# Row maxima of attention sent to the query tiles through DRAM, without a second query transposition

**Profiler page.** The page is one execution under the profiler, slowest core; times in us unless marked ns, Lnnn a source line. Parts: engine busy times, 40 slices in busy tenths (PEclk is TensorE's granted clock), DMA queues, the critical chain, the costliest instruction groups (busy, mean ns, idle before and its releaser), DMA issues.

```text
span 1057.8 us, 17367 instructions
## 1 busy us (share of the span) xinstructions
PE 952.7 (90%) x4894; PEld 526.4 (50%) x4895; DVE 700.5 (66%) x986; ACT 454.9 (43%) x650; POOL 672.0 (64%) x372
## 2 busy tenths in 40 slices
PE   4775697999989999999999999999999999998776
PEld 3554586778877777333333333333333333332666
DVE  5848764455536665576766676766767676777887
ACT  2541122222223222556555565656565555655221
POOL 2539168134530001688988898989889898988643
PEclk9988899899989999999999999999999999999888
DMA  6898435133351112321203110222112221114665
GB/s 213 227 270 287 150 130 184 55 109 109 121 155 43 40 41 55 90 71 36 70 27 100 45 60 30 64 87 58 49 35 69 76 64 30 60 46 118 184 189 155
DMA packets 140912, 105.82 MB, mean 100 GB/s; under 512 B 36672, under 2 KB 130880, under 8 KB 140352
## 3 DMA queue, kind: packets, MB, share of 16 engines
q1 hardware_dynamic: 124768, 75.52, 24.6%
q10 hardware_dynamic: 11360, 15.08, 4.2%
q0 software_dynamic: 4736, 14.68, 4.2%
HBM read 57.28 MB, written 41.94 MB: 94 GB/s over the span
## 4 chain that ended last, share of the span: by engine, by line
PE 66%; DVE 10%; issue 7%; DMA 7%; POOL 4%; ACT 3%; SPq 2%; ACTq 0%; POOLq 0%; DVEq 0%
PE ps L1256 21%; PE ps_s L1248 8%; PE ps_f L1239 8%; PE ps L1133 7%; PE ps_f L1112 6%; PE ps L1213 5%; POOL xd L486 3%; ACT big L704 3%; PE ps_s L1112 3%; DMA wrk<-yd 2%; PE ps L1208 2%; PE ps L1203 2%; DMA xt_in<-xd 2%; DMA kd<-wrk 2%; PE ps_f L1119 2%
## 5 line engine op out<-in xcount | busy, mean ns | idle before, releaser
L947 DVE TENSOR_REDUCE mpart<-ps_f 128x2 f32<-128x1024 f32 x256 | 301.8, 1219 | 143.0 <-PE ps_f L1239 121.6
L704 ACT ACTIVATE big<-ps_s 128x1024 f32<-128x1024 f32 x256 | 262.2, 1024 | 188.5 <-PE ps_s L1248 188.3
L529 POOL TENSOR_TENSOR big<-big 128x1024 f32<-128x1024 f32 x128 | 299.1, 2376 | 0.6
L1256 PE MATMUL ps<-big,mid 128*64 128x512 f32 x1032 | 278.3, 618 | 0.8 <-DVE wrk L813 0.6
L539 POOL TENSOR_TENSOR big<-big 128x1024 f32<-128x1024 f32 x64 | 151.2, 2363 | 64.0 <-ACT big L704 64.0
L1248 PE MATMUL ps_s<-QT_r,KT_r 64*128 64x512 f32 x512 | 117.2, 449 | 8.1 <-ACT big L704 8.1
L1239 PE MATMUL ps_f<-KT_r,QT_r 64*128 64x512 f32 x512 | 95.8, 445 | 2.9 <-DVE mpart L947 2.9
L1239 PEld LDWEIGHTS ps_f<-KT_r,QT_r 64*128 64x128 f32 x512 | 39.1, 184 | 107.7 <-DVE mpart L947 69.5
L1256 PEld LDWEIGHTS ps<-big,mid 128*64 128x64 f32 x1032 | 51.0, 134 | 77.6 <-issue 75.8
L1248 PEld LDWEIGHTS ps_s<-QT_r,KT_r 64*128 64x128 f32 x512 | 49.0, 184 | 80.3 <-issue 75.5
L1112 PE MATMUL ps_f<-big_r,xT_hi 128*128 x232 | 76.8, 412 | 0.0
(11 more groups left out here) (161 smaller groups left out, 1426.8 us busy)
## 6 DMA issues: line engine op xcount, KB each, us to landing
mid<-qd SPq DMA_DIRECT2D x36, 256.0 KB, 2.9
cd<-big SPq DMA_DIRECT2D x33, 256.0 KB, 2.1
qd<-wrk SPq DMA_DIRECT2D x16, 512.0 KB, 3.3
big<-cd SPq DMA_DIRECT2D x16, 512.0 KB, 5.7
yd<-wrk SPq DMA_DIRECT2D x55, 128.0 KB, 1.7
mid<-kd SPq DMA_DIRECT2D x20, 256.0 KB, 4.0
xt_in<-xd SPq DMA_DIRECT2D x39, 128.0 KB, 2.1
big<-L_ffn_expert_gate_up ACTq DMA_DIRECT2D x4, 1024.0 KB, 8.6
```

The costliest lines, as they stand in the source:

```text
L529: nc.gpsimd.tensor_tensor(o, o, probs[:, kt, :, :], ALU.add).then_inc(t_add, 1)
L704: nc.scalar.activation(probs[:, kt, :, :], ps_s[:, :].rearrange("p (h q) -> p h q", h=2), ACT.Exp, scale=SCALE).then_inc(t_e, 1)
L947: V.tensor_reduce(mpart[:, lu % 2, 4 * qt + 2 * e:4 * qt + 2 * e + 2], ps_f[e][:, :].rearrange("p (c k) -> p c k", c=2), AX.X, ALU.max).th ...
L1256: last = mm(ps_ctx[e * DV:(e + 1) * DV, :], v_nat[:, g2, kt, :], probs[:, kt, e, :], start=start, stop=stop)
```

**Starting point.**

| what | value |
|---|---|
| time, median of 3 | 1060.99 us (1060.53 to 1062.62) |
| profiled execution | 1059.72 us, span 1057.8 us |
| granted TensorE clock over the span | 0.968 |
| busy PE / DVE / ACT / POOL | 90% / 66% / 43% / 64% |
| PE busy, 640 to 740 us (attention) | 97.46 of 100 us, granted clock 1.00 |
| PE busy, 1000 to 1057 us (output) | 41.16 of 57 us, granted clock 0.88 |
| store of one MLP tile, issue to landing | 1.7 us (128 KB) |
| load of context rows, issue to landing | 5.7 us (512 KB) |

**Computes.**

```python
xn = layernorm(x)                                   # x: (2, 1024, 256) f32
q, k, v = split(xn @ W_attn)                        # 16 query heads, 4 key heads, d_k 16, d_v 64
q, k = rope(q), rope(k)
probs = softmax(einsum('bkgql,..', q, k) / 4)       # over 1024 keys
attn = (probs @ v).reshape(2, 1024, 1024) @ W_out + b_out
ffn = base_mlp(xn) + sum over the top 2 of 8 experts of w_e * expert_mlp_e(xn)
out = x + attn + ffn
```

**Patch.** The negated maxima no longer go into the natural query tile. VectorE writes them to a small tile and transposes it in 32 by 32 blocks; four DMAs store the pieces to a DRAM tile, and two DMAs load them as one row per head straight into row 48 (and 112) of the transposed query tile, which is now a ring of four slots that both passes use. T2 is gone. Pass one runs two matmuls in every step, ahead of `weighted`, instead of four in every second step behind it; the two maxima banks belong to key halves instead of heads. T1 moves from step 1 to step 2 and K from step 0 to step 1. The loop has two turns of 16 units, and the rows gathered for the MLP go to two staging buffers instead of one. DEN keeps its form. The pass-one gaps begin with 14 MLP tiles left instead of 16.

```diff
-TAIL = 16
+TAIL = 14
...
+UN = 16
...
+        md = nc.dram_tensor("md", (2, 2 * QT, P), F32, kind="Internal").ap()
...
+        y_stage.append(KT_raw[:, 1, :, :].rearrange("p a b -> p (a b)"))
...
-        PRO = [(-3, "T1"), (-3, "K0"), (-3, "K1"), (-2, "T1"), (-1, "T1"), (-1, "T2")]
-
...
-        for lu in range(8):
+        for lu in range(UN):
             k = {0: ["K0"], 1: ["K1"]}.get(lu % 4, [])
-            BODY += [(lu, n) for n in sorted(["T1", "T2", "DEN"] + k, key=lambda n: SLOT[n])]
+            BODY += [(lu, n) for n in sorted(["T1", "DEN"] + k, key=lambda n: SLOT[n])]
...
+            def store_max(it, lu):
+
+                v = lu + 2
+                sp.wait_ge(t_negm, at(it, v, 1, 1))
+                for g in range(4):
+                    sp.dma_start(md[v % 2, :, 32 * g:32 * (g + 1)], negt[32 * g:32 * g + 2 * QT, v % 2, :]).then_inc(t_ms[v % 2], 16)
+
+            def load_max(it, lu):
+
+                v = lu + 2
+                sp.wait_ge(t_ms[v % 2], 64 * (v // 2 + 1) if it is None else it * (32 * UN) + 64 * (v // 2 + 1))
+                for e in range(2):
+                    row = e * ST + MCOL
+                    sp.dma_start(QTs[row:row + 1, v % 4, :].bitcast(F32),
+                                 md[v % 2, e * QT:(e + 1) * QT, :].rearrange("(o t) p -> o (t p)", o=1)).then_inc(t_mx[v % 2], 16)
+
+            store_max(None, -2)
             for n in (NF - 4, NF - 3, NF - 2, NF - 1):
                 store_y(n, n % 2)
             for h in range(2):
                 sp.wait_ge(f_ys[h], YS_ALL[h])
+            load_max(None, -2)
+            store_max(None, -1)
-            with sp.Fori(0, UNITS // 8) as it:
-                for lu in range(8):
+            with sp.Fori(0, UNITS // UN) as it:
+                for lu in range(UN):
 
                     sp.wait_ge(t_misc, before_unit(it, lu))
                     load_q(at(it, lu, 1, 4), lu % 4)
+                    load_max(it, lu - 1)
                     if lu % 4 == 0:
                         sp.wait_ge(t_pv, at(it, lu, 8, 8))
                         load_v(it, lu // 4 + 1)
                     if lu % 4 == 2:
                         sp.wait_ge(t_misc, misc_index(it, lu - 1, "K1") + 1)
                         load_k(it, lu // 4 + 2)
+                    store_max(it, lu)
                     sp.wait_ge(t_nrm, at(it, lu, 1, 3))
                     sp.dma_start(cd[ds(at(it, lu, 1) * P, P), :], ctx_nrm[:, lu % 2, :]).then_inc(t_cst[lu % 2], 16)
-
-                for j in range(4):
-                    sp.wait_ge(o_y[j], it * 32 + 32)
-                sp.dma_start(y_pick_rows[:, ds(it * (8 * D), 8 * D)], y_stage).then_inc(o_pick, 16)
-
+                    if lu % 8 == 7:
+                        part = lu // 8
+                        for j in range(4):
+                            sp.wait_ge(o_y[j], it * 64 + 32 * (part + 1))
+                        sp.dma_start(y_pick_rows[:, ds(it * (16 * D) + part * 8 * D, 8 * D)], y_stage[part]).then_inc(o_pick[part], 16)
+            load_max(None, UNITS - 1)
+
+            for h in range(2):
+                sp.wait_ge(t_mx[h], 32 * (UNITS // 2 + 1))
...
-                    dst = QT1[:, (lu + 3) % 2, :]
-                elif name == "T2":
-                    dst = QT2[:, (lu + 1) % 2, :]
+                    dst = QTs[:, (lu + 3) % 4, :]
...
-            def reduce(it, lu, qt, e):
-
-                dve.wait_ge(t_p1, at(it, lu + 2, 16, 4 * qt + 3 + e))
-                V.tensor_reduce(mpart[:, lu % 2, 4 * qt + 2 * e:4 * qt + 2 * e + 2],
-                                ps_f[e][:, :].rearrange("p (c k) -> p c k", c=2), AX.X, ALU.max).then_inc(t_red, 2)
+            def reduce(it, lu, kt):
+
+                dve.wait_ge(t_p1, at(it, lu + 2, 16, 2 * kt + 2))
+                qt, kc = kt // 2, kt % 2
+                V.tensor_reduce(mpart[:, lu % 2, 4 * qt:4 * qt + 4].rearrange("p (e k) -> p e k", k=2)[:, :, kc],
+                                ps_f[kc][:, :].rearrange("p (e k) -> p e k", e=2), AX.X, ALU.max).then_inc(t_red, 2)
 
             def reduce_one(lu, j):
...
             def negmax(it, lu):
                 dve.wait_ge(t_red, at(it, lu + 2, 16, 16))
-                V.tensor_reduce(q_nat[:, (lu + 2) % 4, :, :].rearrange("p t (e c) -> p t e c", e=2)[:, :, :, MCOL].bitcast(F32R),
+                if it is not None:
+                    dve.wait_ge(t_mx[lu % 2], it * (16 * UN) + 32 * (lu // 2 + 1))
+                V.tensor_reduce(negm[:, lu % 2, 0:2 * QT].rearrange("p (e t) -> p t e", e=2).bitcast(F32R),
                                 mpart[:, lu % 2, :].rearrange("p (t e k) -> p t e k", e=2, k=2),
-                                AX.X, ALU.max, negate=True).then_inc(t_negm, 1)
+                                AX.X, ALU.max, negate=True).then_inc(t_nm, 1)
+                dve.wait_ge(t_nm, at(it, lu + 2, 1, 1))
+                V.transpose(negt[:, lu % 2, :], negm[:, lu % 2, :]).then_inc(t_negm, 1)
 
             def invert(it, lu):
...
-            with dve.Fori(0, UNITS // 8) as it:
-                for lu in range(8):
-                    for qt in range(2):
-                        reduce(it, lu, qt, 0)
-                        reduce(it, lu, qt, 1)
-                    invert(it, lu)
-                    normalise(it, lu)
-                    for qt in range(2, 4):
-                        reduce(it, lu, qt, 0)
-                        reduce(it, lu, qt, 1)
+            with dve.Fori(0, UNITS // UN) as it:
+                for lu in range(UN):
+                    for kt in range(8):
+                        reduce(it, lu, kt)
+                        if kt == 4:
+                            invert(it, lu)
+                        if kt == 6:
+                            normalise(it, lu)
...
+                    cnt = v // 4 * 16 + 16 if it is None else it * (4 * UN) + (v // 4 * 16 + 16)
                     pe.wait_ge(t_q[v % 4], cnt)
-                    for j in range(QT):
-                        last = tr(ps_misc[:, j * P:(j + 1) * P], q_nat[:, v % 4, j, :], ident)
-                elif name == "T2":
-                    v = lu + 1
-                    pe.wait_ge(t_negm, at(it, v, 1, 1))
...
-            def fill_all(it, lu, qt):
-
-                if qt == 0:
+            def fill_pair(it, lu, kt):
+
+                if kt == 0:
                     pe.wait_ge(t_miscev, before_unit(it, lu))
                 g2 = (lu + 2) // 4 % 2
-                for kc in range(2):
-                    for e in range(2):
-                        if kc == 0:
-                            pe.wait_ge(t_red, at(it, lu + 2, 16, 4 * qt - 2 + 2 * e))
-                        mm(ps_f[e][:, kc * 512:(kc + 1) * 512], QT1[e * ST:(e + 1) * ST, lu % 2, qt * P:(qt + 1) * P],
-                           KT[e * ST:(e + 1) * ST, g2, kc * 512:(kc + 1) * 512], start=True, stop=True).then_inc(t_p1, 1)
+                qt, kc = kt // 2, kt % 2
+                pe.wait_ge(t_red, at(it, lu + 2, 16, 2 * kt - 2))
+                for e in range(2):
+                    mm(ps_f[kc][:, e * 512:(e + 1) * 512], QTs[e * ST:(e + 1) * ST, (lu + 2) % 4, qt * P:(qt + 1) * P],
+                       KT[e * ST:(e + 1) * ST, g2, kc * 512:(kc + 1) * 512], start=True, stop=True).then_inc(t_p1, 1)
 
             def scores(it, lu, kt):
                 pe.wait_ge(t_e, at(it, lu, 8, kt + 2))
                 if kt == 0:
-                    pe.wait_ge(t_miscev, before_unit(it, lu))
+                    pe.wait_ge(t_mx[lu % 2], it * (16 * UN) + 32 * (lu // 2 + 1))
                 g2 = lu // 4 % 2
                 for e in range(2):
                     last = mm(ps_s[:, e * 512:(e + 1) * 512], KT[e * ST:(e + 1) * ST, g2, kt * P:(kt + 1) * P],
-                              QT2[e * ST:(e + 1) * ST, lu % 2, :], start=True, stop=True)
+                              QTs[e * ST:(e + 1) * ST, lu % 4, :], start=True, stop=True)
                 last.then_inc(t_s, 1)
 
...
-            with pe.Fori(0, UNITS // 8) as it:
-                for lu in range(8):
+            with pe.Fori(0, UNITS // UN) as it:
+                for lu in range(UN):
                     for kt in range(8):
                         scores(it, lu, kt)
+                        fill_pair(it, lu, kt)
                         if kt == 0:
                             weighted(it, lu - 1, 7, False, True)
                         else:
                             pe.wait_ge(t_e, at(it, lu, 8, kt + 2))
                             if kt == 1:
                                 pe.wait_ge(t_cev, at(it, lu, 1, 1))
-                                pe.wait_ge(t_v[lu // 4 % 2], it * 16 + 16)
+                                pe.wait_ge(t_v[lu // 4 % 2], it * (2 * UN) + (lu // 8 * 16 + 16))
                             weighted(it, lu, kt - 1, kt == 1, False)
-                        if kt % 2 == 0:
-                            fill_all(it, lu, kt // 2)
```

(91 more changed lines are left out.)

**After the run.** The edit saved 0.89% of the run time.

The kernel took 1052.45 us (median of 4, 1049.97 to 1053.09) against 1061.26 us before (1060.53 to 1062.62): 8.8 us less between the medians, and a ratio of 0.9911, 95% interval 0.9891 to 0.9931, so 0.9% less. The profiled execution took 1049.97 us, the lowest of the four.

The account below looks back on a forecast made before the run. The prediction took TensorE to bound attention. Its terms, -11 (units) - 5 (turns) + 5 (start) + 6 (end), gave -5 us, and somewhat more if ScalarE's loop binds less, so 1054 us, range 1040 to 1065.

Parts of the forecast that it names:

- About 0.35 us saved per unit: In attention units, removing four transposes (0.65 us) less what ScalarE's pace takes back saves 0.35 us each, 11 us over 32.
- ScalarE's loop: Scores, exp, next scores: 1.77 us against TensorE's 1.67 us in six steps a unit, giving back some gain.
- The 0.13 us: In a step of attention, the time from the end of exp to the next scores, part of the 1.77 us.
- Spreading moves the same matmuls and removes none: Pass one in every step of attention leaves TensorE the same matmuls; no saving was counted.
- Two turns fewer save 5 us: At attention's loop seams, put at 2.6 us a turn, two turns fewer save 5 us.
- The wait at the start of attention: First scores wait for the last MLP store, then a small load; TensorE stands still about 5 us.
- The later start of the output stage: At attention's end, context loads start about 10 us later behind the last maxima; 6 us on the path.
- The strongest way to slower: In attention, ScalarE takes the transposition's whole gain and both end waits cost 16 us: about 1067 us; chance of slower 0.21.

**Why the prediction was right, and which of its terms were not.**

The time, forecast as 1054 us (1040 to 1065) and faster, came out at 1052.45 us. The direction was right, and so was the mechanism of the removed transposition and of the two ends of attention. Two steps failed: spreading pass one over all steps was put at nothing and is a main part of the gain, and fewer turns of the loop were put at a gain and were a loss. The attention units gave 10.6 us more than forecast and the turns 7.7 us less, so that the time came out so close is partly luck.

- **Main cause.** The kernel is faster because a unit of attention became 0.70 us shorter on average, 21.6 us over the 31 units from the first unit's denominators to the last's. Both halves of the change to a unit carry it. A plain unit (one without K work) went from 16.62 to 15.95 us. With the second query transposition put back into the new kernel it took 16.35 us; with pass one put back into fours, with the order that went with them, 16.32 us. The transposition is thus worth 0.30 to 0.40 us of a plain unit and the spreading with its order 0.27 to 0.37 us, by which of them goes first. These two kernels took 1061.27 and 1063.13 us, and the kernel before, run beside them, 1059.74 and 1060.13 us: either half alone is eaten by the losses at the ends and the seam.
- **"About 0.35 us saved per unit": right for the transposition, half of the whole.** The prediction took the second transposition's 0.65 us of TensorE and had ScalarE's loop (scores, exp, next scores) eat part of it, at 1.77 us in six steps of a unit against 1.67 us of TensorE's work. The loop is 1.69 us: 0.61 to 0.62 us from scores to exp, 1.02 us of exp, and 0.06 us from its end to the next scores. The 0.13 us used for that last piece had been read at step 0, where the scores have a second wait. TensorE's 1.67 us was right: so long is step 1 where the transposition was put back. So the loop holds four of the six steps by 0.02 us, and the one into step 0, at 1.77 us, by 0.10 us. Step 1, at 1.83 us, is held 0.16 us by ScalarE's copy of the contexts, which the sum did not have. Together that is 0.34 us a unit, near the 0.30 us that the estimate took off: its parts were wrong and their sum was luck.
- **"Spreading moves the same matmuls and removes none": the step that failed.** It is true of the work and not of the time, since TensorE had been waiting. In the fours' order a step with scores and weighted alone needs 1.43 us of TensorE but lasts 1.69 us, held by exp, while the step with the four lasts 1.9 to 2.1 us. Spreading moves work into that wait, and most of these steps last 1.69 us. The wait stood in the rows before the change, as 5.8 us in 22 units or 0.26 us a unit, and after it 0.2 us are left in 23 units. In the fours' order without the transposition it is 0.19 us twice in a plain unit. Spreading was worth 0.27 us of a plain unit beside the transposition and, without it, 0.37 us, and 0.56 us of one with K work; that the waits explain all of this is not shown.
- **"Two turns fewer save 5 us": wrong in sign.** A seam (the unit across the loop's jump back) had cost 1.4 us, not 2.6 us: the prediction had taken the average unit's whole excess over a plain one, less K work, for seams. Eight units in succession average 17.19 us and not 17.27 us, and K work is 0.39 us of that and not 0.3 us. And the one seam of the 16-unit turn costs 7.0 us. TensorE stands 2.53 and 1.06 us there, each time until 2.6 to 2.7 us after a 16 KB block of instructions began to arrive. The granted clock is then 0.64 and 0.67 (690 to 695 and 695 to 700 us), which by these shares costs about 3.4 us more, an estimate. With turns of eight units in the new kernel the three seams cost 1.4 to 1.65 us each at a clock of 1.00, 4.6 us in all; that kernel took 1048.04 us, which its spread does not set apart from 1052.45 us. The longer turn made the one seam dearer than the three that it replaced.
- **The wait at the start of attention, put at 5 us: 3.7 us.** The load of the first unit's maxima stood behind the landing of the last MLP store. TensorE stood still for 2.21 us of it, and the rest is matmuls slowed behind the wait. With the load moved ahead of the last four stores, the start took 11.3 us as before the change, against 15.0 us, and the kernel took 1045.40 us. In the kernel with turns of eight, whose start is the same, it took 16.3 us, 5.1 us more than before the change, so the 5 us lay within what executions differ by.
- **The later start of the output stage, put at 6 us: 7.6 us.** The context loads are issued 7.7 us after attention's last matmul instead of 3.8 us before it. With the maxima's stores and loads taken out of their way, 3.8 us came back. The rest is argued, not shown: VectorE scales the contexts 2.1 us later behind the last reciprocal than before the change, about what remains.
- **Not forecast:** the profiled execution was 2.15 us faster by the end of the MLP tiles, in code that the change does not touch; other kernels with the same code there spread over 2.4 us.

In sum -21.6 + 2.7 for the seams + 3.7 + 7.6 - 2.15 = -9.7 us of span. The prediction's own sum, -5 us, gives 1056 us; the last 2 us it added for a loop that might bind less. The strongest way to slower, that ScalarE's loop takes the whole gain, did not come about, since that loop (1.69 us) and TensorE's work in a spread step (1.67 us) are nearly the same length.

**What to carry to other kernels.**

When two engines take turns, compare their loops step by step and not on average: a step where one of them is short of work cannot repay the step where it has too much, and moving the same work evenly was worth about as much here as removing four transposes. Before a new order is put at nothing because it removes no work, look in the rows for a wait that it would fill. Read the price of a hand-over at a step with the same waits as those that the sum is about. A transfer put into an existing queue delays what stands behind it, so the first and the last round of a loop deserve a look of their own.

**What the runs showed of the hardware that was not expected.**

- **A long loop body makes the jump back dear.** In the six kernels with turns of 16 units the seam unit was 4.8 to 9.8 us above its like; with turns of eight units, before the change and with them put back, it was 1.4 to 1.65 us. The instruction queue q8 moved 0.59 to 0.61 MB in the former and 0.28 to 0.29 MB in the latter: from 560 to 960 us it moved nothing with turns of eight, and 11 blocks of 16 KB from 700 to 945 us in the changed kernel. There TensorE's two waits at the seam (2.53 and 1.06 us) end 2.7 and 2.6 us after such a block began to arrive. With the transposition put back, with the first maxima loaded earlier and with the stores moved at the end, five more waits there end 2.55 to 2.75 us after one. That TensorE waits for its instructions is read from these times; no row names what releases it.
- **TensorE's clock after a short stop.** After 2.21 us of waiting at the start of attention, `weighted` took 1.97 us for 1.08 us, near the lower level of 1.2 GHz, and the granted clock from 420 to 430 us was 0.83. Without the wait it stayed at 1.00. The Trainium skill (TensorE: Matmul & The Clock Gate, "What's actually happening") says that the throttled state is the default and that activity releases it; the trace agrees: the clock was 0.83 with the wait, 1.00 without it, and 1.00 again from 430 to 440 us, where TensorE was busy throughout.
- **Changing the form of matmuls costs a little.** `weighted` (128*64) is followed by the denominators, which have the same 64-column form, after 646.89 - 645.98 = 0.91 us, and by transposes (128*128) after 644.74 - 643.73 = 1.01 us. The Trainium skill (TensorEngine Tiling (Array Packing), "Key Properties") says that changing the tiling mode drains TensorE; the trace fits that with about 0.1 us a change, and the drain itself is not seen.
